# A two-direction state scan shares its drives with GpSimd in direction 1, and 64-row products go in pairs

**Profile.** How to read it: one execution, slowest core, us unless ns; L and a number is a source line. 1 busy time by engine, 2 the same in 40 slices (tenths; PEclk the granted TensorE clock), 3 DMA queues, 4 the chain that set the end, 5 groups by cost and what they waited for, 6 DMA issues and landing times.

```text
span 478.8 us, 5165 instructions
## 1 busy us (share of the span) xinstructions
PE 365.4 (76%) x1688; PEld 200.0 (42%) x1688; DVE 331.0 (69%) x695; ACT 185.2 (39%) x306; POOL 177.1 (37%) x126
## 2 busy tenths in 40 slices
PE   2889967976777768778669984866996884947994
PEld 1478854421232223223444431633653472535441
DVE  3686244689999999999554388573677798375275
ACT  3556432588556553655020003612561304620000
POOL 4567820038999965666450000300641000100000
PEclk9999985996999998999968996555698595556998
DMA  8600000000000000000000000000000000000001
GB/s 338 262 1 3 2 1 1 0 0 1 1 0 0 0 0 0 0 0 0 1 1 0 0 1 2 0 0 0 1 0 2 0 1 1 0 0 1 0 1 22
DMA packets 1462, 7.73 MB, mean 16 GB/s; under 512 B 288, under 2 KB 672, under 8 KB 928
## 3 DMA queue, kind: packets, MB, share of 16 engines
q1 hardware_dynamic: 1440, 7.45, 3.9%
HBM read 7.19 MB, written 0.26 MB: 16 GB/s over the span
## 4 chain that ended last, share of the span: by engine, by line
PE 28%; DVE 24%; issue 7%; ACT 4%; POOL 1%; DVEq 0%; POOLq 0%; PEldq 0%
PE psum_a L1538 3%; PE psum_b L1538 3%; DVE room L1158 2%; PE psum_a L1485 2%; PE psum_d L1570 2%; DVE ln_stats L841 2%; ACT room L657 2%; DVE psum_a L917 2%; DVE psum_d L917 2%; PE psum_d L1505 1%; DVE ln_aff L1035 1%; DVE room L1010 1%; PE psum_d L1554 1%; PE psum_c L1554 1%; DVE room L1007 1%
## 5 line engine op out<-in xcount | busy, mean ns | idle before, releaser
L335 POOL TENSOR_TENSOR room<-room 128x1024 f32<-128x1024 f32 x32 | 75.4, 2356 | 25.5 <-DVE room L925 24.1
L1437 PE MATMUL psum_b<-room,pack_g 128*128 128x512 f32 x128 | 62.5, 613 | 6.4 <-POOL room L335 3.7
L561 ACT ACTIVATE room<-psum_c 128x1024 f32<-128x1024 f32 x30 | 30.7, 1024 | 48.3 <-PE psum_c L1430 48.3
L925 DVE TENSOR_TENSOR_SCAN room<-room,psum_a 128x1024 f32<-128x1024 f32 x16 | 36.6, 2287 | 3.5 <-DVE psum_a L917 2.7
L925 DVE TENSOR_TENSOR_SCAN room<-room,psum_d 128x1024 f32<-128x1024 f32 x16 | 36.6, 2287 | 3.4 <-DVE psum_d L917 2.7
L553 ACT ACTIVATE room<-room,m_a 128x1020 f32<-128x1020 f32 x32 | 36.4, 1137 | 1.6 <-DVEq L911 1.6
L1437 PEld LDWEIGHTS psum_b<-room,pack_g 128*128 128x128 f32 x128 | 24.2, 195 | 30.3 <-issue 16.1
L1485 PE MATMUL psum_a<-pack_g,ln_out 128*64 128x128 f32 (+1 forms) x48 | 13.4, 415 | 27.9 <-DVE ln_out L861 27.9
L270 POOL TENSOR_TENSOR room<-room 128x768 f32<-128x768 f32 x8 | 21.5, 2713 | 12.3 <-ACT room L441 4.8
L409 ACT ACTIVATE ln_ve<-ln_mv,pack_gx 128x4 f32<-128x4 f32 x20 | 5.9, 297 | 48.9 <-DVE ln_mv L844 48.9
L396 POOL TENSOR_TENSOR room<-room,c_r 128x1024 f32<-128x1024 f32 x8 | 15.2, 1894 | 24.7 <-DVE c_r L1123 24.7
(11 more groups left out here) (347 smaller groups left out, 806.1 us busy)
## 6 DMA issues: line engine op xcount, KB each, us to landing
pack_gc<-in_gc SPq DMA_DIRECT2D x1, 1593.0 KB, 13.8
pack_gm<-in_gm SPq DMA_DIRECT2D x1, 1196.0 KB, 10.4
pack_gm<-in_gm SPq DMA_DIRECT2D x1, 1192.0 KB, 16.1
pack_g<-in_g SPq DMA_DIRECT2D x1, 1151.5 KB, 6.3
pack_g<-in_g SPq DMA_DIRECT2D x1, 1012.0 KB, 8.1
pack_gx<-in_gx SPq DMA_DIRECT2D x1, 640.5 KB, 3.5
out<-room SPq DMA_DIRECT2D x2, 128.0 KB, 2.4
pack_low<-in_low SPq DMA_DIRECT2D x1, 224.0 KB, 8.1
```

What stands on the lines that cost most here:

```text
L335: pool.tensor_tensor(m_hc[:, k % 2], m_h[:, k % 2], m_cs[k], ALU.mult).then_inc(sem("m_hc"), 1)
L561: act.activation(m_cs[k], PC[:, :], ACT.Copy).then_inc(sem("m_cs"), 1)
L925: dve.tensor_tensor_scan(m_h[:, slot, order], m_da[:, d, slot, order], (PA, PD)[slot][:, order], 0.0, ALU.mult, ALU.add).then_inc(sem("m_h ...
L1437: last = pe.matmul(PB[:, h * 512:(h + 1) * 512], ident, m_hc[:, slot, h * 512:(h + 1) * 512], start=first, stop=last_one, skip_group_check ...
```

**Timings so far.**

| What | Value |
|---|---|
| median of 3 runs | 480.17 us (480.13 to 486.93) |
| profiled execution, its own time / its span | 480.64 us / 478.8 us |
| busy: PE, DVE, ACT, POOL | 365.4, 331.0, 185.2, 177.1 us |
| mean granted TensorE clock | 0.828 of full speed |
| first and last scan start | 110.2 and 227.1 us |
| start of the last two scans, one state apart | 223.52 and 227.13 us |
| output of direction 0 on VectorE | from 174.39 to 178.89 us |
| products and gather of one state on TensorE, in direction 1 | from 197.14 to 199.89 us |
| weighing on GpSimd | 32 x 2.356 us, idle before them 25.5 us |

**Computes.**

```python
# Mamba, for each direction; 16 states, 128 inner channels, each image a sequence of 256 tokens
dA = jnp.exp(dt[..., None] * A)
dBu = dt[..., None] * Bm[:, :, None, :] * xs[..., None]
def combine(c1, c2):
    a1, b1 = c1
    a2, b2 = c2
    return (a1 * a2, a2 * b1 + b2)
_, hs = jax.lax.associative_scan(combine, (dA, dBu), axis=1)
y = jnp.einsum('blds,bls->bld', hs, Cm) + xs * Dvec
y = y * jax.nn.silu(z)
return y @ out_proj_w.T          # y_fwd + flip(mamba(flip(xn))) + x
...
logits = x @ gate_w + gate_b     # experts, twice in the model: 64 -> 8
...
def _ffn(x, ng, nb, w1, b1, w2, b2):
    h = _ln(x, ng, nb)
    h = _swish(h @ w1.T + b1)    # 64 -> 256
    return h @ w2.T + b2
...
h = _ln(x, a_ng, a_nb)
qkv = (h @ qkv_w.T + qkv_b).reshape(B, T, 3, H, hd)
scores = jnp.einsum('bhqd,bhkd->bhqk', q, k) * hd ** (-0.5)
attn = jax.nn.softmax(scores + bias[None], axis=-1)
o = jnp.einsum('bhqk,bhkd->bhqd', attn, v).transpose(0, 2, 1, 3).reshape(B, T, D)
...
h = _ln(x, c_ng, c_nb)
h = h @ pw1_w.T + pw1_b          # 64 -> 128, then a * sigmoid(g)
```

**Change tried.** It does five things.

- In direction 1 the states go in quads. States 0 to 2 of a quad are driven by VectorE in PA or PD as before; for state 3 TensorE spreads B into PC, ScalarE copies it to SBUF (`m_bs`), GpSimd multiplies it with dt * xs (`m_db`), and the decay of state 3 is written by ScalarE into the PSUM bank PD that this leaves free.
- The term xs * D is no longer added by VectorE: TensorE adds it in PB by a product with a diagonal matrix (`m_skip`), and the output is one operation a half.
- At the end of direction 1 VectorE weighs the last state in two halves, gathers and outputs go by halves, and the projection of direction 0 is issued before the last gathers.
- Products with 64 rows are laid alternately in rows 0 to 63 and 64 to 127 of TensorE, neighbours in different halves and different banks: gate logits, first feed-forward weights, q and k, v, and the gated unit's weights. For this the normalisation writes its tile twice (128 columns instead of 64), the turned tiles have 128 rows, and the weights are stored twice.
- Score products alternate between two groups of 32 rows, and attention products between two groups of 32 columns.

```diff
@@ -124,6 +124,8 @@
         m_da = part(0, 2, 2, N)
         m_h, m_hc = part(6 * N, 2, N), part(10 * N, 2, N)
         m_y = part(12 * N, 2, N)
+        m_skip = l1_pad[:].rearrange("p b i j -> p (b i j)")[:, 0:2 * DI].rearrange("p (d j) -> p d j", d=2)
+        m_bs, m_db = part(4 * N, N), part(5 * N, N)
         m_z_tanh = part(12 * N, 2, N)
 
         room2 = sb("room2", [P, 10 * N])
@@ -317,6 +319,10 @@
                 pool.tensor_tensor(m_bc[96:128, d], m_rest[96:128, d], m_bc[96:128, d], ALU.subtract)\
                     .then_inc(sem("m_bc"), 1)
 
+            pool.wait_ge(sem("l1_gate_psum"), 1)
+            for d in range(2):
+                pool.tensor_scalar(m_skip[:, d], cst("ident"), cst("m_d")[:, d:d + 1], None, ALU.mult).then_inc(sem("m_skip"), 1)
+
             pool.wait_ge(sem("m_xs"), 4)
             for d in range(2):
...
@@ -366,9 +373,20 @@
             for n in range(DS):
                 weigh(n, n % 4)
                 beside(n)
-            with pool.Fori(DS // 4, 2 * DS // 4) as i:
+
+            def drive_here(q):
+                pool.wait_ge(sem("m_bs"), q - (DS // 4 - 1))
+                pool.tensor_tensor(m_db, m_dtx[:, 1], m_bs, ALU.mult).then_inc(sem("m_db"), 1)
+
+            with pool.Fori(DS // 4, 2 * DS // 4 - 1) as i:
                 for k in range(4):
                     weigh(i * 4 + k, k)
+                    if k == 0:
+                        drive_here(i)
+            for k in range(3):
+                weigh(2 * DS - 4 + k, k)
+                if k == 0:
+                    drive_here(2 * DS // 4 - 1)
 
...
             act.wait_ge(sem("m_da_edge"), 2)
+            def decay_in_psum(n, k):
+                act.wait_ge(sem("m_h"), n + 1)
+                by_image = (lambda a: a.rearrange("p (b l) -> p b l", l=HW))
+                act.activation(by_image(PD[:, :])[:, :, HW - 1:HW], by_image(m_da[:, 1, k % 2])[:, :, HW - 1:HW], ACT.Copy)
+                act.activation(by_image(PD[:, :])[:, :, 0:HW - 1], by_image(m_dt[:, 1])[:, :, 0:HW - 1],
+                               ACT.Exp, scale=m_a[:].rearrange("p d s -> p (d s)")[:, bass.ds(n, 1)])\
+                   .then_inc(sem("m_da"), 1)
+
             with act.Fori(DS // 4, 2 * DS // 4) as i:
                 for k in range(4):
-                    decay(i * 4 + k, 1, k)
+                    if k == 3:
+                        decay_in_psum(i * 4 + k, k)
+                    else:
+                        exps(i * 4 + k, 1, k)
+                    copy_c(i * 4 + k, k)
+                    if k == 0:
+                        act.wait_ge(sem("m_bs_psum"), i - (DS // 4 - 1))
+                        act.wait_ge(sem("m_db"), i - (DS // 4 - 1))
+                        act.activation(m_bs, PC[:, :], ACT.Copy).then_inc(sem("m_bs"), 1)
             for h in range(2):
                 rstd(1, h)
...
-                turned(0, ACT.Identity, c_in, C, cst(f"c_{name}_ng", 0, C), cst(f"c_{name}_nb", 0, C))
+                turned(0, ACT.Identity, c_in, P, cst(f"c_{name}_ng"), cst(f"c_{name}_nb"))
...
@@ -930,24 +964,60 @@
                     drive(n + slot, d, slot)
                     scan(n + slot, d, slot)
 
+            def shared_drive(q, k):
+                bank = (PA, PD)[k % 2][:, :]
+                dve.wait_ge(sem("m_b_psum"), q * 3 + (DS // 4 + k + 1))
+                dve.wait_ge(sem("m_h"), q * 4 + (k + 1))
+                dve.tensor_tensor(bank, m_dtx[:, 1], bank, ALU.mult).then_inc(sem("m_drive"), 1)
+
+            def shared_scan(q, k):
+                order = slice(None, None, -1)
+                bank = (PA, PD)[k % 2][:, order]
+                dve.wait_ge(sem("m_da"), q * 4 + (k + 1))
+                if k == 3:
+                    dve.wait_ge(sem("m_db"), q - (DS // 4 - 2))
+                    decays, drives = bank, m_db[:, order]
+                else:
+                    dve.wait_ge(sem("m_drive"), q * 3 + (DS // 4 + k + 1))
+                    decays, drives = m_da[:, 1, k % 2, order], bank
+                dve.wait_ge(sem("m_hc"), q * 4 + (k + 3))
+                dve.tensor_tensor_scan(m_h[:, k % 2, order], decays, drives, 0.0, ALU.mult, ALU.add).then_inc(sem("m_h"), 1)
+
+            def quad(q, ks=range(4)):
+                for k in ks:
+                    if k < 3:
+                        shared_drive(q, k)
+                    shared_scan(q, k)
+
             def output(d):
 
-                dve.wait_ge(sem("m_y_psum"), d + 1)
-                for h in range(2):
-                    y, n = m_y[:, d, columns(h)], 2 * d + h + 1
-                    dve.scalar_tensor_tensor(y, m_xs[:, d, columns(h)], cst("m_d")[:, d:d + 1], PB[:, columns(h)], ALU.mult, ALU.add)\
-                       .then_inc(sem("m_y_sum"), 1)
-                    dve.wait_ge(sem("m_y_sum"), n)
-                    dve.scalar_tensor_tensor(y, y, 0.5, m_z[:, d, columns(h)], ALU.mult, ALU.mult).then_inc(sem("m_y"), 1)
+                for h in range(2):
+                    if h == 0:
+                        dve.wait_ge(sem("m_y_psum"), d + 1)
+                    else:
+                        dve.wait_ge(sem("m_summed"), (d + 1) * DS + 2)
+                    dve.scalar_tensor_tensor(m_y[:, d, columns(h)], PB[:, columns(h)], 0.5, m_z[:, d, columns(h)],
+                                             ALU.mult, ALU.mult).then_inc(sem("m_y"), 1)
+
+            def weigh_last():
+
+                dve.wait_ge(sem("m_h"), 2 * DS + 2)
+                dve.wait_ge(sem("m_cs"), 2 * DS)
+                dve.wait_ge(sem("m_summed"), 2 * DS)
+                for h in range(2):
+                    dve.tensor_tensor(m_hc[:, 1, columns(h)], m_h[:, 1, columns(h)], m_cs[3][:, columns(h)], ALU.mult)\
+                       .then_inc(sem("m_hc_last"), 1)
 
             with dve.Fori(0, DS // 2) as i:
                 states(i * 2, 0)
             dve.wait_ge(sem("m_dt"), 2)
             dve.wait_ge(sem("m_dtx"), 2)
-            states(DS, 1)
+            quad(DS // 4, range(2))
             output(0)
-            with dve.Fori(1, DS // 2) as i:
-                states(i * 2 + DS, 1)
+            quad(DS // 4, range(2, 4))
+            for q in range(DS // 4 + 1, DS // 2):
+                quad(q)
+            weigh_last()
             output(1)
...
-                    dve.wait_ge(sem("e_logits"), 2 * m + h + 1)
-                    logits = PD[:, h * 512:h * 512 + HALF * E].rearrange("p (t e) -> p t e", t=HALF)
-                    step(dve.tensor_tensor(e_g[:, half(h)], logits, cst(f"e_gate_b{m}").unsqueeze(1).to_broadcast([P, HALF, E]), ALU.add))
+                    for i in range(2):
+                        dve.wait_ge(sem("e_logits"), 4 * m + 2 * h + i + 1)
+                        logits = (PD, PB)[i][:, h * 512:h * 512 + 2 * E].rearrange("p (t e) -> p t e", t=2)
+                        step(dve.tensor_tensor(e_g[:, HALF * h + i:HALF * h + HALF:2], logits,
+                                               cst(f"e_gate_b{m}").unsqueeze(1).to_broadcast([P, 2, E]), ALU.add))
...
-                normalise(ln_aff, 1, 1)
+                normalise(ln_aff, 1, 1, twice=True)
...
@@ -1431,49 +1506,98 @@
                                      m_bc[:, d, h * 512:(h + 1) * 512], start=True, stop=True)
                 last.then_inc(sem("m_c_psum"), 1)
 
+            def across(dst, s):
+                for h in range(2):
+                    last = pe.matmul(dst[:, h * 512:(h + 1) * 512], pick[:, bass.ds(s, 1)].to_broadcast([P, P]),
+                                     m_bc[:, 1, h * 512:(h + 1) * 512], start=True, stop=True)
+                return last
+
+            def shared_spread(q, k):
+                n, s = q * 4 + k, q * 4 + (k - DS)
+                if k < 3:
+                    pe.wait_ge(sem("m_h"), n + 1)
+                    across((PA, PD)[k % 2], s).then_inc(sem("m_b_psum"), 1)
+                if k == 1:
+                    pe.wait_ge(sem("m_bs"), q - (DS // 4 - 1))
+                else:
+                    pe.wait_ge(sem("m_cs"), n)
+                across(PC, s + DS).then_inc(sem("m_c_psum"), 1)
+                if k == 0:
+                    pe.wait_ge(sem("m_cs"), n + 1)
+                    across(PC, s + 3).then_inc(sem("m_bs_psum"), 1)
+
             def gather(n, slot, first, last_one):
                 pe.wait_ge(sem("m_hc"), n + 5)
                 for h in range(2):
                     last = pe.matmul(PB[:, h * 512:(h + 1) * 512], ident, m_hc[:, slot, h * 512:(h + 1) * 512],
                                      start=first, stop=last_one, skip_group_check=True)
                 last.then_inc(sem("m_summed"), 1)
-                return last
+
+            def gather_last(n, slot):
+                for h in range(2):
+                    if n == DS - 1:
+                        pe.wait_ge(sem("m_hc"), n + 5)
+                    else:
+                        pe.wait_ge(sem("m_hc_last"), h + 1)
```

(165 more changed lines are left out.)

11 lines of the change are left out of this document (5 added, 6 removed).

**Effect.**

| | before | after |
|---|---|---|
| median of 4 runs | 480.26 us | 464.75 us (462.59 to 465.4) |
| profiled execution, its own time / its span | 480.64 / 478.8 us | 464.89 / 463.0 us |
| mean granted TensorE clock of the profiled run | 0.828 | 0.833 |
| busy: PE, DVE, ACT, POOL | 365.4, 331.0, 185.2, 177.1 | 353.9, 324.0, 189.9, 184.9 us |

What follows compares the result with a forecast made beforehand. VectorE was taken to set the pace in direction 1. Gains of 3.8 + 3.0 + 2.7 + 10.6 = 20.1 us gave 460, put at 461 us as some pairing would be hidden; 8 times in 10 between 454 and 468.

Steps and rivals of the forecast that it cites:

- The way to a slower kernel: Direction 1: TensorE drops to half clock, 16 states at 5.5 instead of 3.3 us add 35 us, 495 us; chance 0.01.
- A quad of states gains 1.2 us on VectorE and gives 0.3 back: Direction 1, four quads: one drive each to GpSimd, whose five products take 11.8 of 13.2 us; gain 3.8 us.
- The output of direction 0 falls from 4.5 to 1.5 us: Output of direction 0: no sum with xs (0.7 us twice), product reads PSUM; gain 3.0 us.
- The end of the scan gains 2.7 us: Last scan to second residual sum: half-wise weighing and earlier projection cut 9.9 us to about 7.2.
- Each feed-forward gains 1.9 us: Both feed-forwards: two 64-row products over 512 columns, 3.8 us in a row, cost one when paired; 1.9 us each.
- q, k and v gain 4.3 us: Dense layers, q, k and v: paired 64-row products save 4.3 us on the path.
- Gate logits gain about 2 us in all: Gate logits of both expert layers: paired 64-row products save about 2 us.
- Scores, attention products and gated unit gain 3 us: Dense layers: scores, attention products and the gated unit together save 3 us.
- Wider normalisation and more small sums cost 2.5 us: Dense layers: normalising twice as wide, wider transposes and more small sums return about 2.5 us, leaving net 10.6.

**Why the prediction was right, and which of its steps missed.**

The prediction was 461 us, between 454 and 468; the kernel took 464.75 against 480.26. The main cause of the outcome is as forecast and in two parts: less work on VectorE in and behind the scan's direction 1, and 64-row products side by side in TensorE's row halves. The scan's two stretches got 8.9 us shorter, everything behind them 12.1. With the scan's part alone the kernel took 473.4 us, and the two stretches were 8.9 us shorter there too (61.94 to 55.77, 9.93 to 7.23). With the pairs alone it took 470.8. With the full change but each pair put back into one row half it took 476.7 us, 11.9 more than the changed kernel, and the stretches with pairs lost 12.6 us, all that they had gained: the gain behind the scan is the row halves' (in q, k and v with a part from the clock, below). The way to a slower kernel that the prediction named, TensorE at half clock in direction 1, did not occur: the granted clock was 1.00 from 124 to 228 us. The Trainium skill, "TensorEngine Tiling (Array Packing)", section Theoretical Speedup, gives a factor of up to 2 for products with at most 64 rows. The trace agrees: two products of 1.9 us each ran in 2.1 us together.

Point by point:

- *A quad of states gains 1.2 us on VectorE and gives 0.3 back because GpSimd, with five products, is late for the scan of state 3: 3.8 us in all.* Four quads at 1.2 less 0.3 make 3.6, not 3.8. A later quad went from 14.4 to 13.56 us, near the 0.9 forecast; the quads together gained about 3.0 us. The mechanism was another one. VectorE lost 0.78 us at the drive of state 1, because TensorE's extra B product, the one for GpSimd's drive, waited for ScalarE's copy of C and held up the next gather and B product. With that product moved behind the B product of state 1 the wait vanished, but a quad still took 13.33 us and VectorE now waited 0.35 us for GpSimd at state 3. Both limits lay within 0.3 us of each other; the prediction had named the second.
- *The output of direction 0 falls from 4.5 to 1.5 us.* It took 1.26 us. Together with the quads, direction 1 fell by 6.2 us where 6.8 were forecast.
- *The end of the scan gains 2.7 us,* by weighing the last state in halves and projecting direction 0 earlier. It gained 2.70; the parts were not tried one by one.
- *Each feed-forward gains 1.9 us.* This step missed in one of two. The second gained 1.72. The first gained nothing (13.76 and 13.79 us), though its products did run side by side: VectorE's products with two inputs in SBUF were busy 4.17 us for four while GpSimd worked on SBUF, and TensorE's second products waited for the first two of them, which took 2.96. Without two of GpSimd's operations there, each took 0.69 us and the stretch fell to 12.69 us; even then it is 1.1 us under the one of before, not 1.9. The profile of before had shown the slow products, with 3.73 us for three of them under the same GpSimd work. The Trainium skill, "SBUF — State Buffer", section SBUF: two separate sides, calls the port pair of VectorE and GpSimd an exclusive lock, held for the whole instruction by whichever starts first, when the VectorE instruction has two inputs in SBUF and the GpSimd instruction reads SBUF; the trace agrees, down to the 2.44 us of the output product of before, where the same instruction took 0.69 us elsewhere.
- *q, k and v gain 4.3 us.* They gained 6.45. The pairs alone give 5.06 us; the other 1.39 goes with TensorE's clock, which stood at 0.50 through this stretch before and, in the full change, was back at 1.00 from 317 to 321 us. That return came in every profiled kernel with both parts of the change and paired products (four, each with 10.74 or 10.75 us for the stretch), later in the one with the pairs alone, and not in this stretch in the three kernels with unpaired products. What makes the clock return was not isolated.
- *Gate logits gain about 2 us in all.* They gained 3.3 us, 1.6 in each layer: VectorE has nothing else to do there, and its waits for them fell from 3.9 to 2.1 us in the second layer.
- *Scores, attention products and gated unit gain 3 us.* They gained 1.0. The attention stretch took 23.54 us, and 23.53 with the scan's part alone, where scores and attention products stood in the old order: their new order was worth nothing here. VectorE waits mostly for ScalarE in that loop (2.00 us at the first row sums). Where the clock stood at half until about 343 us, with each pair in one row half, the stretch took 26.32 us, so TensorE counts there too when it is slow.
- *Wider normalisation and more small sums cost 2.5 us.* The cost was mis-sized: a normalised half came 0.13 us later (9.02 to 9.15 us between the two halves in the first feed-forward), and all stretches without pairs behind the scan together lost about 0.4 us.

Summed up, the touched stretches gained 20.9 us where 20.1 were forecast, by errors that cancelled. The distance to the 461 us lies in code that the change hardly touched, in two places; the forecast had taken the clock of the run before as given there.

The first is the start. In the profiled run TensorE's clock stood at half from about 25 to 31 us, and the first drive came at 112.42 us, 3.6 later than before. The early code was the same in five further kernels, but for the unused products that one of them has there. Their first drives came at 110.71 us (the scan's part alone), 109.11 (each pair in one row half), 112.15 (the extra B product moved), 108.88 (two GpSimd operations left out) and 124.30 us (eleven unused products in TensorE's early gaps). At 109.11 and 108.88 the clock was at 1.00 from 24 to 32 us, in the others below it. So the fall is not a fixed cost of the scan's code. Whether the change makes it likelier stays open: of the changed kernel and its two variants with paired products and the same early code, two profiled runs had it and one had not. With the unused products the clock fell before the first of them ran, and they did not bring it back.

The second is direction 0, at 60.15 us instead of 58.67. The clock stood at half until 124 us, 11.5 us behind the first drive (until about 116 us, 7 behind it, before). GpSimd, held up by a late gather, made VectorE's scans wait 2.05 us (0.62 before), and ScalarE 0.82 us more. This one is not of a single run: in all five profiled kernels with both parts of the change the clock came back 11.5 to 12.8 us behind the first drive and direction 0 took 60.0 to 60.7 us; before the change, with the scan's part alone and with the pairs alone it came back after 7 us and direction 0 took 58.6 to 58.7. So some 1.5 us seem to belong to the full change, though neither part alone pays them; why the clock comes back later is open.

**What to carry to other kernels.**

Products with at most 64 rows were worth pairing in the row halves where an engine waited for TensorE; before counting on it, look at who ends the wait after the pair, as VectorE instructions with two SBUF inputs beside a busy GpSimd left nothing of the gain in the first feed-forward. When one engine's work is handed to another, follow also the helpers' order (here the extra product on TensorE and its copy on ScalarE), and expect a second limit close behind the first. Before judging a difference of under 1%, compare the granted clock and one milestone in code that was not touched; where the milestone moves in every variant with the change, count it as the change's.

**What was not expected of the hardware.**

- TensorE's clock can stand at half while TensorE is busy throughout: with eleven unused products in its early gaps it showed 0.50 from 20 to 36 us, with 4.00 us busy in each 4, and came back at about 40 us. The Trainium skill, "TensorE: Matmul & The Clock Gate", section What's actually happening, says that activity releases the throttle; in that stretch the measurement shows otherwise.
- A scan whose decays come from PSUM and whose drives come from SBUF takes 2.26 to 2.29 us, against 2.29 the other way round, while GpSimd works; the scan of state 3 paid nothing for the exchange.
- Runs of one kernel fall into steps by their mean clock: the kernel with the extra B product moved took, in single runs, 464.7 us at 0.833, 462.3 at 0.840 and 460.0 at 0.846.
